# Reordering the start, the softmax stage and the conv preparation of a fused fp32 attention and feed-forward kernel on one core

## What was changed

Six dummy matmuls, the first layer and one more dummy become seven dummies; the first layer, the second and the third are placed between pairs of the S matmuls. ScalarE casts chunks 2 and 3 of w1 before it loads the table of the exponential; VectorE casts chunks 2 and 3 of w2 before the softmax and takes the low part of w1's chunk 3 before the reciprocal. The preparation of conv 0 moves one to two tiles earlier on ScalarE and VectorE, and the cast of the last down chunk one tile later. Half of the context matmuls move from before y(0) to before the last row block of y(0).

```diff
--- before.py
+++ after.py
@@ -384,11 +384,11 @@
             w1_part(1)
             act.wait_ge(mlp_mm, 2)
             nc.scalar.activation(h2[:, :], h2_ps, ACT.Gelu, bias=part("b1")).then_inc(gelus, 1)
+            w1_part(2)
+            w1_part(3)
             load_table(ACT.Exp, 1)
-            w1_part(2)
             act.wait_ge(soft, 3)
             nc.scalar.activation(att_exp[:, :], logits[:, :], ACT.Exp, accum_out=att_sum[:, :]).then_inc(att_exp_ok, 1)
-            w1_part(3)
             load_table(ACT.Gelu, 2)
 
             act.wait_ge(first_bias_mm, 1)
@@ -465,16 +465,16 @@
 
             for t in range(1, NT - 2):
                 hi_of_cond(t + 1)
-                if t == NT - 3:
+                if t == NT - 4:
+                    main_hi_part(0, False)
                     act.wait_ge(zeros_ok, 4)
                     edge_hi_parts()
                 else:
                     if t == 1:
                         act.wait_ge(down_in, 16)
-                    nc.scalar.copy(down_hi[:, t - 1, :], down_raw[:, t - 1, :]).then_inc(down_hi_ok, 1)
+                    c = min(t - 1, Q - 1)
+                    nc.scalar.copy(down_hi[:, c, :], down_raw[:, c, :]).then_inc(down_hi_ok, 1)
                 gelu(t)
-                if t == NT - 4:
-                    main_hi_part(0, False)
             hi_of_cond(NT - 1)
             hi_parts(ffn_raw, ffn_hi, ffn_in, ffn_hi_ok)
             hi_of_z(0, False)
@@ -528,6 +528,8 @@
             nc.vector.tensor_tensor(w2_lo[:, 0, :], w2_raw[:, 0, :], w2_hi[:, 0, :].bitcast(F32), ALU.subtract).then_inc(w2_lo_ok, 1)
             w2_hi_part(1)
             w1_lo_part(1)
+            w2_hi_part(2)
+            w2_hi_part(3)
 
             dve.wait_ge(small_in, 16)
             dve.wait_ge(mlp_mm, 3)
@@ -536,9 +538,8 @@
             nc.vector.tensor_reduce(att_max[:, :], logits[:, :], AX.X, ALU.max).then_inc(soft, 1)
             dve.wait_ge(soft, 2)
             nc.vector.tensor_scalar(logits[:, :], logits[:, :], att_max[:, 0:1], None, ALU.subtract).then_inc(soft, 1)
-            w2_hi_part(2)
             w1_lo_part(2)
-            w2_hi_part(3)
+            w1_lo_part(3)
             dve.wait_ge(att_exp_ok, 1)
             nc.vector.reciprocal(att_inv[:, :], att_sum[:, :]).then_inc(soft, 1)
             dve.wait_ge(soft, 4)
@@ -548,7 +549,6 @@
             nc.vector.tensor_tensor(att_tiles[:, :, :], att[:, :].unsqueeze(1).broadcast_to([B, NT, KC]),
                                     cpart("batch_tile", B).unsqueeze(2).broadcast_to([B, NT, KC]),
                                     ALU.mult).then_inc(soft, 1)
-            w1_lo_part(3)
             w2_lo_part(3)
 
             dve.wait_ge(att_mm, 1)
@@ -617,7 +617,6 @@
             bias_cond(1)
             lo_of_cond(1)
 
-            dve.wait_ge(small_in, 16)
             dve.wait_ge(ctx_mm, 1)
             nc.vector.tensor_tensor(ctx_sb[:, :, :], ctx_ps.rearrange("p (g b) -> p g b", g=GROUPS),
                                     part("ctx_bias").unsqueeze(2).broadcast_to([P, GROUPS, B]), ALU.add).then_inc(ctx_ok, 1)
@@ -637,11 +636,18 @@
                 nc.vector.tensor_copy(edge_view(3 * ER, 0), main_view(main_lo, 0, 1).bitcast(F32)).then_inc(prep_lo, 1)
 
             dve.wait_ge(mix_bias_in, 16)
-            for t in range(1, NT - 3):
+            for t in range(1, NT - 4):
                 bias_cond(t + 1)
                 residual(t - 1)
                 lo_of_cond(t + 1)
                 bias_y(t)
+            bias_cond(NT - 3)
+            residual(NT - 5)
+            lo_of_cond(NT - 3)
+            main_lo_part(0, False)
+            dve.wait_ge(zeros_ok, 4)
+            edge_lo_parts(0)
+            bias_y(NT - 4)
 
             def z_parts(g, slot_used):
                 for v in range(2):
@@ -708,12 +714,9 @@
                     row = x1[:, bass.ds(g * TG + u, 1), :].rearrange("p t l -> p (t l)")
                     nc.vector.tensor_tensor(row, out_ps[u][:, :], row, ALU.add).then_inc(out_ok, 1)
 
-            main_lo_part(0, False)
             bias_cond(NT - 2)
             residual(NT - 4)
             lo_of_cond(NT - 2)
-            dve.wait_ge(zeros_ok, 4)
-            edge_lo_parts(0)
             bias_y(NT - 3)
             bias_cond(NT - 1)
             residual(NT - 3)
@@ -786,6 +789,8 @@
                     pe.wait_ge(x1_ok, t - 1)
                 for q in range(Q):
                     if t == 0:
+                        if q == Q - 1:
+                            ctx_part(2).then_inc(ctx_mm, 1)
                         pe.wait_ge(s_hi_ok, q + 1)
                         pe.wait_ge(s_lo_ok, q + 1)
                     mm = three(y_ps[u][:, :], cond_hi_sb[:, u, q, :], cond_lo_sb[:, u, q, :], s_hi[:, q, :], s_lo[:, q, :],
@@ -804,30 +809,34 @@
                 return mm
 
             pe.wait_ge(ones_ok, 1)
-            keep_warm(6)
-            pe.wait_ge(small_in, 16)
-            pe.matmul(h1_ps, part("w0"), part("emb_t"), start=True, stop=True).then_inc(mlp_mm, 1)
-            keep_warm(1)
-
-            def s_kind(lhs, rhs, d):
-                for q in range(Q):
+            keep_warm(7)
+
+            def s_kind(lhs, rhs, d, blocks=range(Q)):
+                for q in blocks:
                     pe.matmul(s_ps[q][:, :], lhs[:, d, q * P:(q + 1) * P], rhs[:, d, :],
                               start=d == 0 and lhs is w1_hi and rhs is w2_hi, stop=False)
 
             for d in range(2):
                 pe.wait_ge(w1_hi_ok, d + 1)
                 pe.wait_ge(w2_hi_ok, d + 1)
-                s_kind(w1_hi, w2_hi, d)
+                s_kind(w1_hi, w2_hi, d, (0, 1))
                 if d == 0:
+                    pe.wait_ge(small_in, 16)
+                    pe.matmul(h1_ps, part("w0"), part("emb_t"), start=True, stop=True).then_inc(mlp_mm, 1)
+                s_kind(w1_hi, w2_hi, d, (2, 3))
+                if d == 0:
+                    pe.wait_ge(w1_lo_ok, 1)
+                    s_kind(w1_lo, w2_hi, 0, (0, 1))
                     pe.wait_ge(gelus, 1)
                     pe.matmul(h2_ps, part("w1"), h1[:, :], start=True, stop=True).then_inc(mlp_mm, 1)
                 pe.wait_ge(w1_lo_ok, d + 1)
-                s_kind(w1_lo, w2_hi, d)
+                s_kind(w1_lo, w2_hi, d, (2, 3) if d == 0 else range(Q))
+                pe.wait_ge(w2_lo_ok, d + 1)
+                s_kind(w1_hi, w2_lo, d, (0, 1))
                 if d == 0:
                     pe.wait_ge(gelus, 2)
                     pe.matmul(logits_ps, h2[:, :], part("w2"), start=True, stop=True).then_inc(mlp_mm, 1)
-                pe.wait_ge(w2_lo_ok, d + 1)
-                s_kind(w1_hi, w2_lo, d)
+                s_kind(w1_hi, w2_lo, d, (2, 3))
 
             for q in range(Q):
                 for d in range(2, Q):
@@ -850,7 +859,6 @@
             pe.wait_ge(ctx_terms, 1)
             pe.wait_ge(first_bias_ok, 1)
             ctx_part(0)
-            ctx_part(2).then_inc(ctx_mm, 1)
             y(0)
             for t in range(1, NT - 2):
                 cond(t + 1)
```

## The program it belongs to

```python
x = x + attn(cond(x, cond_128))        # per-sample 32x32 channel mix, then sparse 512x512 matmul, GELU
x = x + ffn(cond2(x, cond_128))        # grouped conv over 512 positions, then linear + mixture of LoRA

# cond: two GELU layers on (32,128), a third gives 8 logits, softmax -> att
agg_w = einsum('bk,koi->boi', att, weight);  agg_b = att @ bias_k
out = einsum('boi,bih->boh', agg_w, x) + agg_b[:, :, None]
# attn
S = einsum('ds,td->st', w1, w2) * sparse_mask;  y = gelu(einsum('bds,st->bdt', x, S) + b2)
# cond2: conv1d, 9 taps, 4 groups, plus ctx = c @ c_weight.T and a bias
# ffn
base = x @ W_org.T;  q = x.mean(1) @ Wq.T;  coeffs = softmax(q @ keys.T / sqrt(128))
h = einsum('bsi,eir->bser', x, lora_down)
delta = einsum('be,bser,ero->bso', coeffs, h, lora_up);  return base + delta
```

## The kernel as it stood

| what | value |
|---|---|
| time, median of 3 | 140.63 us (140.45 to 140.72) |
| profiled execution, its own time | 139.34 us |
| its span | 137.5 us |
| TensorE matmul (PE) busy | 130.4 us, 95% of the span |
| weight loads (PEld) busy | 113.9 us, 83% |
| VectorE (DVE) / ScalarE (ACT) / GpSimd (POOL) busy | 92.7 / 50.0 / 39.4 us |
| chain that ended last | PE 89%, DVE 2%, DMA 2%, issue 2%, ACT 1% |
| granted TensorE clock | 0.997 |

### One profiled run, no edit

The page is one execution under the profiler, slowest core; times in us unless marked ns, Lnnn a source line. Parts: engine busy times, 40 slices in busy tenths (PEclk is TensorE's granted clock), DMA queues, the critical chain, the costliest instruction groups (busy, mean ns, idle before and its releaser), DMA issues.

```text
span 137.5 us, 2123 instructions
## 1 busy us (share of the span) xinstructions
PE 130.4 (95%) x776; PEld 113.9 (83%) x776; DVE 92.7 (67%) x148; ACT 50.0 (36%) x84; POOL 39.4 (29%) x49
## 2 busy tenths in 40 slices
PE   7899999999999389999999999999999999999991
PEld 7668678788888388999898998898998888999891
DVE  0629869587774997974997957747955777716131
ACT  4466043344444674159822045303062303013000
POOL 4047599999934019224240000000000000000000
PEclk9999999999999999999999999999999999999998
DMA  4999995305599934900040059130040000120012
GB/s 158 364 333 386 395 407 221 119 8 90 74 300 224 307 74 149 155 1 5 0 153 0 0 170 138 53 102 0 0 153 0 0 0 0 63 94 0 0 73 80
DMA packets 23464, 16.66 MB, mean 121 GB/s; under 512 B 17537, under 2 KB 18209, under 8 KB 23073
## 3 DMA queue, kind: packets, MB, share of 16 engines
q1 hardware_dynamic: 22752, 14.85, 36.5%
q0 software_dynamic: 144, 1.05, 2.5%
q10 hardware_dynamic: 560, 0.66, 1.4%
HBM read 12.36 MB, written 4.20 MB: 120 GB/s over the span
## 4 chain that ended last, share of the span: by engine, by line
PE 89%; DVE 2%; DMA 2%; issue 2%; ACT 1%; SPq 0%; DVEq 0%
PE bank L756 18%; PE bank L757 17%; PE bank L758 17%; PE bank L896 6%; PE bank L814 6%; PE bank L897 6%; PE bank L901 6%; PE bank L777 4%; DMA small_sb<-in_small 2%; PE bank L871 2%; PE bank L875 1%; PE bank L876 1%; PE bank L872 1%; PE bank L873 1%; PE bank L883 1%
## 5 line engine op out<-in xcount | busy, mean ns | idle before, releaser
L896 PE MATMUL bank<-w_hi,down_hi 128*128 128x256 f32 x64 | 16.5, 290 | 0.0
L897 PE MATMUL bank<-w_hi,down_lo 128*128 128x256 f32 x64 | 16.0, 283 | 0.0
L756 PE MATMUL bank<-ffn_hi,w_hi 128*128 128x512 f32 (+1 forms) x36 | 13.6, 376 | 0.0
L757 PE MATMUL bank<-ffn_lo,w_hi 128*128 128x512 f32 (+1 forms) x36 | 13.2, 368 | 0.0
L758 PE MATMUL bank<-ffn_hi,w_lo 128*128 128x512 f32 (+1 forms) x36 | 13.2, 367 | 0.0
L757 PE MATMUL bank<-up_lo,w_hi 128*128 128x512 f32 (+1 forms) x36 | 13.2, 366 | 0.0
L756 PE MATMUL bank<-up_hi,w_hi 128*128 128x512 f32 (+1 forms) x36 | 13.2, 366 | 0.0
L758 PE MATMUL bank<-up_hi,w_lo 128*128 128x512 f32 (+1 forms) x36 | 13.2, 365 | 0.0
L756 PE MATMUL bank<-s_hi,cond_hi_sb 128*128 128x512 f32 x32 | 13.1, 410 | 0.0
L757 PE MATMUL bank<-s_lo,cond_hi_sb 128*128 128x512 f32 x32 | 12.5, 391 | 0.0
L758 PE MATMUL bank<-s_hi,cond_lo_sb 128*128 128x512 f32 x32 | 12.5, 390 | 0.0
(11 more groups left out here) (132 smaller groups left out, 305.3 us busy)
## 6 DMA issues: line engine op xcount, KB each, us to landing
x<-in_x SPq DMA_DIRECT2D x8, 256.0 KB, 7.5
spilled<-x SPq DMA_DIRECT2D x8, 256.0 KB, 4.8
main<-spilled SPq DMA_DIRECT2D x8, 256.0 KB, 2.8
out<-x SPq DMA_DIRECT2D x7, 256.0 KB, 2.1
w_raw<-in_attn_w SPq DMA_DIRECT2D x4, 256.0 KB, 4.3
mask_sb<-in_mask SPq DMA_DIRECT2D x2, 512.0 KB, 6.1
w_raw<-in_lora_down SPq DMA_DIRECT2D x1, 1024.0 KB, 7.4
w_raw<-in_ffn_w SPq DMA_DIRECT2D x1, 1024.0 KB, 8.7
```

The lines of the kernel that those rows point to most:

```text
L756: pe.matmul(dst, lhs_hi, rhs_hi, start=first, stop=False)
L757: pe.matmul(dst, lhs_hi, rhs_lo, start=False, stop=False)
L896: pe.matmul(dst, down_hi[:, q, cols], z_hi_sb[:, q, :], start=q == 0, stop=False)
L897: pe.matmul(dst, down_lo[:, q, cols], z_hi_sb[:, q, :], start=False, stop=False)
```

## Expected

TensorE was taken to set the end, busy 95% of the span and 89% of the chain of waits. The terms summed as 140.63 - 2.55 - 0.6 - 0.4 = 137.1 us, range 135.4 to 138.6.

## Timing with the edit

Change in run time: -2.3%.

The changed kernel takes 137.46 us (median of four executions, 137.09 to 137.65) against 140.68 us (140.45 to 140.92) for the kernel before: ratio 0.9768, 95% interval 0.9740 to 0.9795, so 3.2 us less. Ratios leave out executions over 1.5% above the fastest of their kernel; medians and the counts of executions further down take all of them. The span of its profiled execution is 135.8 us against 137.5 us, 1.7 us less, so the trace of before that stands above accounts for only about half of the gain.

What follows compares the result with a forecast made beforehand.

Steps and rivals of the forecast that it cites:

- The wait goes whole: In front of conv 0: with its preparation moved earlier, TensorE's whole wait of 2.55 us disappears.
- GELU 4: On ScalarE, behind conv 0's earlier preparation: comes 1 to 2 us later, which no matmul waits for before conv 0.
- The size of this term: TensorE's removed wait in front of conv 0, called the surest gain and counted at 2.55 us.
- No new wait behind conv 0: Behind conv 0: z parts start some 1.8 us earlier against 2.55 for TensorE, yet no new wait was expected.
- its only way to a slower kernel: Later second-weight casts and the delayed down part open waits over 3.8 us before h 0 or delta 0: about 141.3; slower 0.03.
- The start: First S matmuls: S begins 0.9 us earlier, but the first layer (about 0.3) moves inside; 0.6 us saved.
- an earlier full pace: S matmuls, slow until about 10.5 us: the pace may double earlier, worth up to 2 us, counted at 0.4 on average.
- The closed gap as the cause of the early full pace: TensorE's 0.53 us gap before the first layer: with it closed, the matmul pace may double earlier than about 10.5 us.
- The context split: Half of the context matmuls moved to before the last row block of y(0): gains about nothing.
- The sum of 3.55 us: Whole kernel: 2.55 us for conv 0's wait, 0.6 for S beginning earlier and 0.4 for the pace doubling earlier.

## Looking back

### Why the time fell by 3.2 us, and where the forecast of 137.1 us erred

**The main cause is the 2.55 us for which TensorE stood idle in front of conv 0, which cost twice: as the wait itself and as the fall of the clock that it brought in most executions.** With the earlier preparation of conv 0 alone, the kernel took 137.61 us against 140.92 (ratio 0.9793, 0.9725 to 0.9862); the whole change took 137.46 us (0.9768, 0.9740 to 0.9795). The other parts together add little: alone they gave 140.24 us, ratio 0.9958 with an interval up to 1.0001.

**The wait goes whole: right.** The forecast read that ScalarE's casts could end near 43.3 us and VectorE's copies near 43.9, ahead of TensorE's arrival at 46.0. They ended at 43.7 and 44.3, and conv 0 follows the last cond without a wait. The regrouped block was there in time. GELU 4 came 2.7 us later (44.98 instead of 42.28), not 1 to 2, but no matmul waited for it.

**The size of this term: wrong, 2.55 us forecast, about 3 us measured (3.3 by the medians, 2.9 by the ratio, whose interval of 1.9 to 3.9 us doesn't by itself exclude 2.55).** What was missing is the clock. In 22 of 32 executions of the kernel before, with 2.55 us without a matmul in front of conv 0, the mean granted clock was 0.985 to 0.988, and their median time was 141.0 us; in the other 10 it was 0.997 or more, and their median was 139.6 us. With the preparation moved, all four executions were at the full clock, with a median of 137.6 us. That is a gain of 2.0 us against the full clock and of 3.4 us against the lower one. In a trace of an execution with the lower clock it reads 0.53 and 0.61 in the two stretches from 50 to 54 us, matmuls of 256 columns come every 0.21 us instead of 0.12, and the way from conv 0 to h 0 is 1.55 us longer. That the idleness is what does it was shown by filling the wait with ten dummy matmuls: conv 0 still began at 48.7 us, no execution out of ten showed a clock under 0.997, and the time fell by 1.0 us to 139.48 (ratio 0.9936, 0.9892 to 0.9979). The forecast was read from the trace of an execution in which the clock had held; its own time of 139.34 us, under the median of 140.63, was the one sign of it. The four executions of the kernel before that the whole change was compared with took 140.45 to 140.92 us, as those at the lower clock do; their clocks are not on record.

The Trainium skill, in "TensorE: Matmul & The Clock Gate", section "What's actually happening", says that the array runs at one of two clocks, 1.2 or 2.4 GHz, by its recent activity. The trace agrees: 0.21 us for 256 columns is the lower of these levels and 0.12 us, with a small cost, the upper. The same page, section "HAM oscillation — how this bites in real kernels", tells of a kernel in which waits for a DMA send the array back to the lower clock. The trace agrees that a wait does it; here it was a wait for another engine's copies, and the 2.55 us of it were followed by the fall in 22 of 32 executions.

**No new wait behind conv 0: wrong, 0.38 us came back.** TensorE is ready for delta 0 about 2.1 us earlier (69.6 instead of 71.7), VectorE only 1.54 us: its low part of h ended at 71.42 and now ends at 69.88:

```profile
69.19 2.23 DVE L702 TENSOR_TENSOR w_lo<-mask_sb,w_hi 128x512 fp32r<-128x512 f32 x2
...
67.65 2.23 DVE L708 TENSOR_TENSOR w_lo<-mask_sb,w_hi 128x512 fp32r<-128x512 f32 x2
```

The first row is of the kernel before, the second of the changed one. The forecast had seen the difference (1.8 against 2.55 us) and took it for slack. At full clock the balance is 2.55 - 0.38 = 2.2 us, and executions at full clock did fall from 139.6 to 137.6 us with the preparation alone. In front of h 0, where the forecast saw its only way to a slower kernel, no wait opened. That case was also added up wrongly: waits of 3.8 us on top of 137.1 us make 140.9, not 141.3 us.

**The start, 0.6 us plus 0.4 us for an earlier full pace: wrong, a few tenths of a microsecond came of it at most.** With the new start alone the kernel took 140.24 us (ratio 0.9958, 0.9916 to 1.0001); among executions at a like clock it was 0.3 us (139.3 against 139.6) and 0.5 us (140.5 against 141.0) quicker.

S did begin 0.6 us earlier. In the trace of the changed kernel the full pace came at about 6 us instead of about 10.5, and TensorE was 2 us ahead after the first two chunks. It then waited for operands of S, for the attention weights, for the low part of cond 0 and, 0.85 us, for the last block of S. That block's cast stands on ScalarE behind the wait for a small store of bias rows, which was issued at 17.1 us and landed at 24.4. So cond 2 began at 27.05 us, later than the 26.55 in the trace before.

The store held the cast back with the old start too: four of its five traces show a wait of 0.34 to 0.65 us in front of this block, and cond 2 began between 26.55 and 26.97 us, so the half microsecond between the two traces is hardly more than that spread. With the new start alone cond 2 began at 26.55, and the same cast was again released by the store. With the cast put ahead of the store's wait, the wait in front of the last block was gone, cond 2 began at 26.71 and conv 0 0.63 us earlier than in the changed kernel; the time was 136.29 us (ratio 0.9678, 0.9586 to 0.9770), which points the same way but doesn't stand clear of the changed kernel's interval. The full pace came only near 10 us in that trace, so what an early full pace is worth without this wait isn't shown. The forecast followed the softmax and the row product and didn't look at what else ScalarE's order binds to the last S cast.

**The closed gap as the cause of the early full pace: not borne out.** With the gap cut from 0.53 to 0.21 us and nothing else changed, S still ran at half pace until about 10.3 us, and the kernel took 140.05 us (ratio 0.9967, 0.9916 to 1.0019).

**The context split: about nothing was forecast, and nothing shows against it.** It now stands in front of the last S block, in time in which TensorE of the changed kernel waits anyway (0.85 us more behind it). It wasn't tried alone.

The sum of 3.55 us lay near the measured 3.2 us, but partly by luck, as two errors nearly cancelled: 1.0 us for a start that gave a few tenths at most, and 0.4 to 0.7 us missing from the conv term.

### What to carry to other kernels

Price an idle stretch of TensorE of some microseconds at its length and what the clock loses behind it, and look at the granted clock of many executions, not of one trace; where the profiled execution is quicker than the median, ask whether the clock held in it and fell in the others. Where such a wait can't be removed, dummy matmuls into a free bank are a cheap cure (1.0 us by the medians here). And before crediting a faster start, follow each engine's own program order to the first point where all meet: here a wait for a 4 KB store ahead of a cast held TensorE for 0.85 us and took much of this one.

### What the hardware showed

- Of 52 executions of kernels with an idle stretch in front of conv 0 (2.5 to 2.6 us in the four traces of them), 33 showed the lower mean clock (0.984 to 0.988); of the 22 without it (12 with the wait removed, 10 with it filled) none did. In the one trace of such an execution the fall comes 1.0 us after the work resumes, not during the idleness. What decides it in one execution and not in another was not tried.
- At the start the pace doubles at different moments in executions of the same instruction order: by about 6 us in one trace of the new start and near 9.5 and 10 us in two others. In the five traces with the old start it came between about 9 and 10.5 us. What decides it was not found. The granted clock reads 1.00 there throughout, so only the steps between matmuls show it. Two of the four executions with the reordered cast had spans of 133.7 and 133.8 us against 135.2 in the traced one; an early full pace would fit, but no trace of them exists.
- A store of 4 KB, issued by ScalarE while the core's transfers moved about 380 to 420 GB/s (17 to 22 us), took 6.1 us to land before (issued at 17.8) and 7.3 us in the changed kernel (issued at 17.1). Over all eight traces it was issued between 17.1 and 17.8 us and landed between 23.9 and 24.7 us: issuing it earlier did not make it land earlier.
